# Low parts one block later, statistics redistributed, and the first tile spread over two images in a two-layer attention and convolution kernel

### What does this kernel compute?

```python
def _gn(v, G=32, eps=1e-5):
    g = v.reshape(B_, G, C_ // G, H_, W_)
    m = jnp.mean(g, axis=(2, 3, 4), keepdims=True)
    s = jnp.var(g, axis=(2, 3, 4), keepdims=True)
    return ((g - m) / jnp.sqrt(s + eps)).reshape(v.shape)

def _L0_conv_ref(x, w_qkv, w_out, b_out):      # 4 heads of 32
    q, k, v = split(einsum('bchw,oc->bohw', x, w_qkv))
    k = softmax(k, axis=-1)                    # over the pixels
    context = einsum('bhdn,bhen->bhde', k, v)
    out = einsum('bhde,bhdn->bhen', context, q)
    return einsum('bchw,oc->bohw', out, w_out) + b_out

x = x + _L0_conv_ref(_gn(x), w_qkv, w_out, b_out)
x = x + conv3x3(_gn(x), weight)
```

### What does the change do?

In image 0 the high part of a block stays in its block, and its low part is taken in the next block, behind the Gram addition. In block 0 alone the key product of the next block stands behind the first half of the transposes instead of ahead of it. The sixteen statistics of image 1 are dealt out as 2, 2, 1, 2, 1, 2, 1, 2, 1, 1, 1 over blocks 0 to 10 (before: 1, 1, 2 repeated over blocks 0 to 11), and its moments, mean and variance are taken earlier within their blocks. The first four statistics of image 2 move from blocks 12 to 15 of image 0 to blocks 0 to 3 of image 1, two statistics a block there. The windows of the first tile, made in blocks 6 to 12 of image 0, are made in blocks 6 to 15, and their high and low parts in blocks 0 to 2 of image 1. Four weights that only the chain needs are loaded by SyncE behind the image instead of by ScalarE ahead of it. In the last step the root of the second normalisation stands on VectorE ahead of one of the tile's operations (`outer`) instead of behind the unit. The event `split` is now two events, in the order that they had on each engine in the other images.

```diff
-FIRST_TILE = {6: [("differences", 0)], 7: [("far", 0), ("outer", 0)], 8: [("weighted", 0), ("high", 0, 0)],
-              9: [("near", 0), ("low", 0, 0)], 10: [("ends", 0), ("load_tile", 2), ("high", 0, 1)],
-              11: [("low", 0, 1), ("high", 0, 2)], 12: [("low", 0, 2)]}
+FIRST_TILE = {(0, 6): [("differences", 0)], (0, 7): [("outer", 0)], (0, 12): [("far", 0)], (0, 13): [("weighted", 0)],
+              (0, 14): [("near", 0)], (0, 15): [("ends", 0), ("load_tile", 2)],
+              (1, 0): [("high", 0, 0), ("low", 0, 0)], (1, 1): [("high", 0, 1), ("low", 0, 1)],
+              (1, 2): [("high", 0, 2), ("low", 0, 2)]}
+
+FIRST_STATS = (2, 2, 1, 2, 1, 2, 1, 2, 1, 1, 1, 0, 0, 0, 0, 0)
...
-    i, j = (q + 1, b + 4) if b < 12 else (q + 2, b - 12)
-    return [("stat", i, j), ("load_stat", BLOCKS * (i - 1) + j + 2)] if i < IMAGES else []
+    i, at = (q + 1, (b + 4,)) if b < 12 else (q + 2, (b - 12,))
+    if q == 1 and b < 4:
+        at = (2 * b, 2 * b + 1)
+    return [event for j in at for event in (("stat", i, j), ("load_stat", BLOCKS * (i - 1) + j + 2))] if i < IMAGES else []
...
     for b in range(BLOCKS):
-        out += [("key", b + 1), ("turn", b, 0), ("max", b + 1), ("evict", b, 0), ("exp", b + 1)]
+        out += {12: [("mean", 1), ("deviation", 1)], 13: [("variance", 1), ("eps", 1)]}.get(b, [])
+        out += [("key", b + 1), ("turn", b, 0)] if b else [("turn", b, 0), ("key", b + 1)]
+        out += [("max", b + 1), ("evict", b, 0), ("exp", b + 1)]
         out += [("gram", b - 1), ("add_gram", b - 1)] if b else [("add_cov", 0, 0)]
+        out += [("scale_key", 1)] if b == 14 else []
+        out += [("moments", 1)] if b == 11 else []
+        out += [("split_low", b - 1)] if b > HEAD_BLOCKS else []
         out += [("turn", b, 1), ("evict", b, 1)]
-        out += [] if b < HEAD_BLOCKS else [("split", b)]
+        out += [] if b < HEAD_BLOCKS else [("split_high", b)]
         out += moment_events(0, b) if b else []
-        out += {12: [("mean", 1), ("deviation", 1)], 13: [("variance", 1), ("eps", 1)], 14: [("scale_key", 1)]}.get(b, [])
         out += [("prepare", b - 1)] if 1 <= b < 6 else []
         out.append(("load", b + RING))
-        for _ in range(0 if b > 11 else 2 if b % 3 == 2 else 1):
+        for _ in range(FIRST_STATS[b]):
             j = next(pending)
             out += [("stat", 1, j), ("load_stat", j + 2)]
-        out += [("moments", 1)] if b == 11 else []
-        out += [("pivot", 2)] if b == 12 else []
-        out += stat_events(0, b) if b > 11 else []
-        out += FIRST_TILE.get(b, [])
-    return out + [("gram", BLOCKS - 1), ("add_gram", BLOCKS - 1), ("fold", 0, 0)]
+        out += FIRST_TILE.get((0, b), [])
+    out += [("gram", BLOCKS - 1), ("add_gram", BLOCKS - 1), ("split_low", BLOCKS - 1), ("fold", 0, 0), ("pivot", 2)]
+    return out
...
             chain(n)
-            out.extend(unit_events(next(units)))
-            out += [("root", p)] if n == 7 else []
+            beside = unit_events(next(units))
+            if n == 7:
+
+                beside.insert(beside.index(("outer", beside[0][1] // UNITS + 1)), ("root", p))
+            out.extend(beside)
...
-        out += [("add_gram", s), ("split", s)]
+        out += [("split_high", s), ("add_gram", s), ("split_low", s)]
...
         out += stat_events(q, b)
+        out += FIRST_TILE.get((q, b), [])
...
+            for dst, src in ((mask, head_mask), (wv_sb, w_value), (wq_sb, w_query), (wo_sb, w_out)):
+                sp.dma_start(dst[:, :], src).then_inc(chain_weights_loaded, 16)
...
-            for dst, src in ((gmat, group_mean), (b_sb, b_out), (wk_raw, w_key), (mask, head_mask), (wv_sb, w_value),
-                             (wq_sb, w_query), (wo_sb, w_out)):
+            for dst, src in ((gmat, group_mean), (b_sb, b_out), (wk_raw, w_key)):
```

More of the change, by code:

```diff
@@ L358, in build @@
         conv_weights_loaded = sem("conv_weights_loaded")
+        chain_weights_loaded = sem("chain_weights_loaded")
         constants_set = sem("constants_set")
@@ L669, in gram_product @@
                     pe.wait_ge(tap_sums_ready, q)
-                if q + 1 < IMAGES and b == (13 if q else 12):
+                if q + 1 < IMAGES and b == (13 if q else 11):
                     pe.wait_ge(dev_ready, q + 2)
-                if q == 0 and b == 13:
+                if q == 0 and b == 12:
                     pe.wait_ge(var_eps_ready, 2)
@@ L710, in chain @@
                 pe.wait_ge(chain_in, CHAIN * p + n + 1)
+                if p == 0 and n == 1:
+                    pe.wait_ge(chain_weights_loaded, 16 * 4)
                 if p + 1 == IMAGES:
@@ L762, in step @@
                         pe.wait_ge(moments_ready, at[0] + 1)
-                        pe.wait_ge(gram_added, BLOCKS * (at[0] - 1) + (12 if at[0] == 1 else 13))
-                        pe.wait_ge(cov_added, moments_before(at[0] - 1, 12))
+                        pe.wait_ge(gram_added, BLOCKS * (at[0] - 1) + (11 if at[0] == 1 else 13))
+                        pe.wait_ge(cov_added, moments_before(at[0] - 1, 10 if at[0] == 1 else 12))
                         column(MEAN, gmat[:, :], moments[:, 0:1]).then_inc(mean_done, 1)
@@ L767, in step @@
                         pe.wait_ge(var_in_ready, at[0] + 1)
-                        pe.wait_ge(gram_added, BLOCKS * (at[0] - 1) + (13 if at[0] == 1 else 14))
-                        pe.wait_ge(cov_added, moments_before(at[0] - 1, 13))
+                        pe.wait_ge(gram_added, BLOCKS * (at[0] - 1) + (12 if at[0] == 1 else 14))
+                        pe.wait_ge(cov_added, moments_before(at[0] - 1, 12 if at[0] == 1 else 13))
                         column(VAR, gmat[:, :], var_in[:, :]).then_inc(var_done, 1)
@@ L796, in _ @@
             head_moments(HEAD_BLOCKS - 1)
-            pe.wait_ge(weights_loaded, 16 * 7)
+            pe.wait_ge(weights_loaded, 16 * 3)
             pe.wait_ge(constants_set, CONSTANTS)
@@ L908, in step @@
                         evict(*at)
-                    elif what == "split":
+                    elif what == "split_high":
                         part_high(at[0])
@@ L1085, in fold @@
                     dve.wait_ge(chain_out, CHAIN * p + n)
+                if p == 0 and n == 2:
+                    dve.wait_ge(chain_weights_loaded, 16 * 4)
                 if n == 0:
@@ L1249, in step @@
                              "first_rows": first_rows, "last_row": last_row, "fold": fold, "root": root, "max": running_max, "add_gram": add_gram,
-                             "add_cov": add_moments, "split": part_low, "second": take_second, "pivot": pivot, "moments": take_moments,
+                             "add_cov": add_moments, "split_low": part_low, "second": take_second, "pivot": pivot, "moments": take_moments,
                              "deviation": take_deviation, "eps": take_eps, "scale_key": scale_key, "prepare": prepare_weights}
@@ L1276, in _ @@
             dve.wait_ge(ident_loaded, 16)
-            dve.wait_ge(weights_loaded, 16 * 7)
+            dve.wait_ge(weights_loaded, 16 * 3)
             take_deviation(0)
```

### Where does the old version spend its time?

How to read it: one execution, slowest core, us unless ns; L and a number is a source line. 1 busy time by engine, 2 the same in 40 slices (tenths; PEclk the granted TensorE clock), 3 DMA queues, 4 the chain that set the end, 5 groups by cost and what they waited for, 6 DMA issues and landing times.

```text
span 1768.7 us, 26600 instructions
## 1 busy us (share of the span) xinstructions
PE 1724.0 (97%) x9632; PEld 1391.3 (79%) x9632; DVE 1439.6 (81%) x2212; ACT 1060.6 (60%) x1752; POOL 80.7 (5%) x93
## 2 busy tenths in 40 slices
PE   7978999999999999999999999999999999999998
PEld 6756778888888888888888888888888788888665
DVE  5764688988888888888888888898888887878897
ACT  2655576666666666666666666666666556554332
POOL 1000000000000000000000000010000000000000
PEclk9988999999999999999999999999999999999999
DMA  7643366674676666576567657667466545555586
GB/s 291 214 158 103 101 213 202 199 241 151 215 244 196 187 218 203 195 224 208 182 220 221 210 180 222 202 198 233 161 209 217 176 141 175 173 159 150 168 242 167
DMA packets 68718, 343.55 MB, mean 194 GB/s; under 512 B 7664, under 2 KB 12016, under 8 KB 44272
## 3 DMA queue, kind: packets, MB, share of 16 engines
q1 hardware_dynamic: 58368, 275.34, 43.0%
q0 software_dynamic: 9072, 66.06, 18.5%
q10 hardware_dynamic: 1152, 0.46, 0.1%
HBM read 207.62 MB, written 133.17 MB: 193 GB/s over the span
## 4 chain that ended last, share of the span: by engine, by line
PE 92%; DVE 5%; ACT 1%; issue 1%; DMA 1%; SPq 0%; POOL 0%; DVEq 0%; ACTq 0%; POOLq 0%
PE conv_ps L577 15%; PE conv_ps L579 14%; PE conv_ps L578 14%; PE wide_ps L639 12%; PE gram_ps L678 12%; PE gram_ps L702 7%; PE wide_ps L648 6%; PE wide_ps L655 6%; PE conv_ps L625 2%; PE gram_ps L707 1%; DMA x_tile<-in_x 1%; PE conv_ps L591 1%; DVE e_block L1041 1%; DVE x_stats L975 1%; PE conv_ps L594 1%
## 5 line engine op out<-in xcount | busy, mean ns | idle before, releaser
L577 PE MATMUL conv_ps<-win_hi,wc_hi 128*128 128x512 f32 x1104 | 494.0, 447 | 0.0
L579 PE MATMUL conv_ps<-win_hi,wc_lo 128*128 128x512 f32 x1104 | 441.7, 400 | 0.0
L578 PE MATMUL conv_ps<-win_lo,wc_hi 128*128 128x512 f32 x1104 | 440.7, 399 | 0.0
L844 ACT ACTIVATE xt<-wide_ps 128x512 f32<-128x512 f32 x256 | 152.8, 597 | 450.5 <-PE wide_ps L648 449.1
L639 PE MATMUL wide_ps<-x_ring,wk_now 128*128 128x512 f32 x512 | 249.9, 612 | 14.2 <-ACT e_block L827 9.9
L678 PEld LDWEIGHTS gram_ps<-xt,et 128*128 128x128 f32 x2048 | 247.3, 191 | 13.9 <-issue 3.5
L577 PEld LDWEIGHTS conv_ps<-win_hi,wc_hi 128*128 128x128 f32 x1104 | 208.9, 189 | 57.1 <-issue 20.6
L578 PEld LDWEIGHTS conv_ps<-win_lo,wc_hi 128*128 128x128 f32 x1104 | 209.2, 190 | 56.0 <-issue 18.9
L678 PE MATMUL gram_ps<-xt,et 128*128 128x129 f32 x2048 | 250.1, 274 | 2.6 <-ACT et L847 1.5
L579 PEld LDWEIGHTS conv_ps<-win_hi,wc_lo 128*128 128x128 f32 x1104 | 208.6, 189 | 53.3
L872 ACT ACTIVATE win_hi<-points 128x1024 fp32r<-128x1024 f32 x184 | 196.3, 1067 | 86.3 <-DVE points L1187 77.5
(11 more groups left out here) (172 smaller groups left out, 2085.0 us busy)
## 6 DMA issues: line engine op xcount, KB each, us to landing
x_ring<-in_x SPq DMA_DIRECT2D x128, 512.0 KB, 9.1
out<-far_sum SPq DMA_DIRECT2D x63, 1024.0 KB, 6.2
out<-stage POOLq DMA_DIRECT2D x63, 1024.0 KB, 11.9
x_pair<-in_x SPq DMA_DIRECT2D x114, 512.0 KB, 5.7
x_tile<-in_x SPq DMA_DIRECT2D x48, 1152.0 KB, 5.4
x_tile<-in_x SPq DMA_DIRECT2D x16, 1088.0 KB, 5.0
x_tile<-in_x SPq DMA_DIRECT2D x4, 512.0 KB, 13.1
points<-in_x SPq DMA_DIRECT2D x3, 512.0 KB, 9.9
```

Of the source, the lines that this page charges most:

```text
L577: pe.matmul(ps_out, w_hi, m_hi, start=start, stop=False)
L578: pe.matmul(ps_out, w_hi, m_lo, start=False, stop=False)
L579: return pe.matmul(ps_out, w_lo, m_hi, start=False, stop=stop)
L844: act.activation(xt[:, s % 2, SUB * h:SUB * (h + 1), 1:GRAM], xt_ps.rearrange("n (s c) -> n s c", c=CH), ACT.Identity).then_inc(xt_ready, 1)
```

### How fast was the old version?

| | us |
|---|---|
| time, median of 3 (1766.33 to 1767.01) | 1766.8 |
| profiled execution, its own time | 1770.51 |
| its span | 1768.7 |
| TensorE busy | 1724.0 (97%) |
| VectorE busy | 1439.6 (81%) |
| ScalarE busy | 1060.6 (60%) |

### What was expected?

The prediction took the first image's pass to be bound by the order of waits, not one engine. Its terms, -19 + 3.5 - 1 = -16.5 us, gave 1750 us, between 1740 and 1760.

### Faster or slower?

The edit saved 1.3% of the run time.

| | before | after |
|---|---|---|
| median (us) | 1766.9 | 1743.2 |
| lowest to highest (us) | 1766.3 to 1767.7 | 1742.6 to 1744.5 |
| ratio to before, 95% interval | | 0.9867 (0.985 to 0.9884) |
| span of the profiled execution (us) | 1768.7 | 1741.9 |

The change takes 23.7 us off the time by the medians. The two profiled spans differ by 26.8 us; the profiled execution of the kernel before (1770.5 us) was itself 3.6 us above the median of its kernel, so part of the difference between the spans belongs to that one execution.

The account below looks back on a forecast made before the run.

Parts of the forecast that it names:

- VectorE's wait for ScalarE's high part was the brake: First image's last eight blocks: VectorE stands 28.0 us for high parts before low parts, starting the next running maximum late.
- The 9.2 us a block of the prediction: Key product at 78.67 us to image 1's first at 152.29 us: eight blocks take 73.6 us, 9.2 us each.
- moving tile work and statistics out of the blocks adds to it: First image's last eight blocks: work moved out, counted with the later low part in one 19 us gain.
- The 19 us of the eight blocks: First image's last eight blocks: 54.5 us instead of 73.6, a gain of 19 us.
- bubbles: Same eight blocks: about 1.2 us of waiting kept at each of three covariance products, and 3 us of others.
- The 3.5 us that the moved work was to cost in image 1's first blocks: Image 1's first blocks: VectorE gets three low parts and two more statistics, 6.4 us, 3.5 us of it felt.
- The moved root of the last step, forecast at 1 us: Near the end: the moved root should take about 1 us from the 2.1 us wait.
- nearly gapless at 5.25 us a block: Until the eighth key product: TensorE repeats a block every 5.25 us with almost no gaps.
- The way to the slower side: Blocks 0 to 7: VectorE waits on pair loads, chain stretches; 8 us gained, 13 lost, 1772 us; slower given 0.05.

### Why was the prediction right, and where its terms were off?

The main cause of the gain is the low part, taken one block later. With that alone the kernel took 1746.7 us, 0.9869 (0.9851 to 0.9886) of the kernel before; the whole change has 0.9867 (0.985 to 0.9884). The last eight blocks of image 0 ("the eight blocks" below) went from 73.8 to 54.0 us with it, and to 51.2 us with everything. The prediction of 1750 us, between 1740 and 1760, named this cause first, and the time of 1743.2 us lies in its range. The gain by the medians was 23.7 us where its sum had 16.5 us, because, by the profiled executions, each of its terms, and one that it left out, was missed to the same side. Its steps, one by one:

**That VectorE's wait for ScalarE's high part was the brake: right.** The chain of the kernel before, in these blocks (start, us, what):

```profile
86.88 1.30 DVE e_block L1041 x2
...
90.47 0.95 ACT x_parts L854
...
92.59 2.47 DVE x_stats L975 x4
95.05 1.12 DVE weighted L1173
96.18 1.22 DVE e_block L1041 x2
```

The running maximum (`e_block`) needs 1.30 us, then the chain goes through ScalarE to its high part at 90.47 us. VectorE may not go on until then; the statistics and the tile work behind the wait, 3.6 us, follow only now. So the next running maximum starts at 96.18 us, 9.3 us after the last, where TensorE needs 5.25 us. Both ends of the loop show among the waits of these eight blocks before (total us, times, longest):

```profile
DVE x_parts L1057 <- ACT x_parts L854: 23.0, 7, 5.0
ACT e_block L827 <- DVE e_block L1041: 17.4, 7, 5.3
```

After the change the first of them is no longer listed for these blocks, the second is down to 2.1 us, and from the third of these blocks on the chain is almost all TensorE's own.

The 9.2 us a block of the prediction is an average. The eight rounds before took 5.3 to 11.1 us, and one 16.7 us, in which the moments of image 1 (1.0 us of VectorE) stood behind the wait too and the clock fell. That round took 10.1 us with the low part alone and 8.2 us with the whole change.

The Trainium skill ("Perfetto Trace Analysis", section "Identifying the Most-Contended Engine") advises to optimise the engine with the highest occupancy first, and in "Optimization Strategy" to look for the gaps and have their dependencies start sooner. Here VectorE was busy 62% of the stretch (45.52 of 73.78 us), TensorE 78% by its matmuls and 61% by its weight loads, and no engine's work was the limit: the second advice fits the trace. The low part alone left VectorE nearly as much work as before (44.29 us) and took the stretch to 54.0 us.

**That moving tile work and statistics out of the blocks adds to it: wrong in this sense, that the two parts remove the same wait.** With the low part put back and all else changed, the eight blocks took 58.1 us: 15.7 us less than before, since less work stood behind the wait (a round of 6.9 us where one before took 9.3). With the low part alone they took 54.0 us, 19.8 us less. Together they gave 22.6 us, not 35.5. Beside the delayed low part the redistribution was worth about 3 us in the eight blocks and 1 us in the blocks ahead of them, where the new dealing of the statistics took the stretch from key product 2 to 8 from 33.3 to 32.4 us.

**The 19 us of the eight blocks: too small by 3.6 us.** The sum was 47.8 us of work and 6.6 us of bubbles (three waits of 1.2 us and 3 us of others); measured were 49.6 us of busy TensorE and 1.7 us idle. The work was 1.8 us more than forecast. The term that was mis-sized is the bubbles, by 4.9 us: 1.2 us of waiting at each covariance product were kept, and TensorE's weight loads waited for a low part once, for 0.2 us. The chain after the change shows the covariance product, from 97.15 us and 1.92 us long, directly ahead of the next key product at 99.07 us.

**The 3.5 us that the moved work was to cost in image 1's first blocks: 2.3 us against the kernel before, but 6.0 us against the low part alone.** The low part alone makes these blocks shorter as well (54.7 instead of 58.4 us; TensorE's wait at the first key product is 0.7 instead of 3.0 us, the clock 1.00 instead of 0.94), and the redistribution then lengthens them to 60.7 us. That the forecast came near 2.3 us is luck: it did not have the first effect, and it had the second too small. The chain of the whole change shows the place:

```profile
155.69 0.96 ACT win_hi L888
156.66 1.23 DVE win_lo L1210
158.12 0.30 DVE form_sum L1133
...
158.92 3.37 PE gram_ps L717 x16
```

The first tile's high and low part stand ahead of a step of the attention chain, and TensorE waits 3.0 us for that chain (1.2 us before) and then makes the covariance product in 3.37 us instead of 1.92 us. TensorE's waits, with the whole change and before (total us, times, longest):

```profile
PE gram_ps L717 <- DVE square_mean L1134: 3.0, 1, 3.0
...
PE gram_ps L702 <- DVE square_mean L1116: 1.2, 1, 1.2
```

The granted clock (0.97, 0.84, 0.85) of the stretches from 150 us on, in the whole change:

```profile
150.00:160.00 10.00, 6.33 (x39) 5.08 (x40) 6.00 (x13) 6.44 (x10) 0.00 (x0) 0.97 0.51 181
160.00:170.00 10.00, 9.06 (x65) 8.76 (x65) 5.57 (x16) 6.01 (x10) 0.55 (x1) 0.84 0.18 53
170.00:180.00 10.00, 10.00 (x42) 7.49 (x42) 7.17 (x12) 5.60 (x12) 0.00 (x0) 0.85 0.50 146
```

With the low part alone the clock stayed at 1.00 through these blocks:

```profile
155.00:165.00 10.00, 7.45 (x52) 6.11 (x50) 5.44 (x16) 4.11 (x7) 0.00 (x0) 1.00 0.44 148
165.00:175.00 10.00, 9.06 (x69) 8.21 (x68) 6.45 (x18) 7.25 (x13) 0.55 (x1) 1.00 0.32 104
```

With all of the change but the first tile, which was put back into image 0, they took 56.3 us, so the tile carries 4.4 of the 6.0 us; the rest was not tested alone. Hence the redistribution as a whole came out at nothing: on one chip the change without it took 1744.4 us and the whole change 1744.2 us. With the tile put back and the rest kept the kernel took 1741.6 us, 0.984 (0.9824 to 0.9857), the fastest of all; whether that beats the whole change was not measured on one chip.

**The moved root of the last step, forecast at 1 us: about 2 us.** Five profiles with the root at its new place took 1555.3 to 1556.0 us from image 1's block 5 to the end, three with the old place 1557.8 to 1558.0 us. TensorE's wait fell by 1.1 us (2.1 to 1.0), as forecast. The rest was not priced: after the longer wait the work behind it ran in part at half clock (0.57 and 0.58 in two stretches of 4 us behind it, against 0.81 and 0.76 after the change).

**Left out of the sum: the start.** The prediction took TensorE to be nearly gapless at 5.25 us a block up to the eight blocks, which would be 42 us for blocks 0 to 7; they took 45.8 us, so there was something to gain. The first key product came 1.4 us earlier and blocks 0 to 7 took 2.3 us less. Of this 1 us is the dealing of the statistics; the four weights that no longer stand ahead of the image may have given 0.9 us, which the spread of 31.3 to 32.8 us over five profiles does not settle. The order in block 0 shows no effect that stands out of this spread.

**The way to the slower side.** It said that pair buffers would not refill in time for two statistics a block. The wait exists (3.3 us of VectorE for pair loads in 44 to 205 us after the change, 0.4 us before), and the chain that ended last runs through two pair loads of 4.9 and 4.3 us there. Little of it is felt: the first two rounds of the eight blocks took 6.0 and 5.6 us (5.3 and 5.6 before), the next 5.3 us.

### What carries over to other kernels?

When an engine waits in order for a partner and other work stands behind the wait, all of that work is added to the round; taking the waited-for operand one round later removes the wait (here without a cost that the runs show), and clearing work away from behind the wait is a second remedy for the same loss, so their gains do not add. Work moved out of a stretch has to be priced in the stretch that receives it: here 3 us gained in one place and 1 us in another were lost again in the blocks that received the work (6.0 us, 4.4 of them with the tile that stood ahead of a dependent chain). A part that does the whole job is found by running it alone, not only by taking it away: with the low part taken away the kernel still had 0.9911 of the time before, and with the low part alone it already had 0.9869.

### What did the runs show of the hardware?

In the last eight blocks of image 0, 6.5 to 7.8 of the 22.6 us that the kernel before lost against the change were clock and not waiting. Four neighbouring windows of the kernel before show the order of things (window, length, busy time of TensorE's matmuls, its weight loads, VectorE, ScalarE and GpSimd, granted clock, DMA share, GB/s):

```profile
120.00:124.00 4.00, 2.15 (x20) 1.91 (x18) 3.86 (x6) 0.59 (x2) 0.00 (x0) 1.00 0.59 188
124.00:128.00 4.00, 1.78 (x8) 1.78 (x9) 2.16 (x4) 2.06 (x4) 0.00 (x0) 0.58 0.79 257
128.00:132.00 4.00, 2.00 (x10) 1.71 (x9) 0.81 (x1) 1.26 (x2) 0.00 (x0) 0.50 0.05 18
132.00:136.00 4.00, 3.11 (x5) 1.60 (x6) 3.19 (x10) 1.09 (x2) 0.00 (x0) 0.50 0.01 2
```

From 122.2 us on TensorE stood idle for 4.1 us, waiting for VectorE's Gram addition; behind that the granted clock is 0.50, the lower of its two levels (1.2 instead of 2.4 GHz), and the covariance product that ended the wait took 3.8 us instead of 1.92 us. The Trainium skill ("TensorE: Matmul & The Clock Gate", section "HAM oscillation — how this bites in real kernels") describes this for long waits on transfers: the work that follows one starts throttled. The trace agrees, here for a wait on VectorE. With the low part put back and the rest of the change kept this cost was not paid: TensorE still idled 7.6 of 58.1 us there, in waits of at most 2.9 us, at a granted clock of 1.00.

How much the clock costs differs between executions of one kernel. Fourteen more executions of the kernel before took 1766.1 us at a mean granted clock of 0.993 up to 1773.6 us at 0.987; the profiled one had 0.988 and took 1770.5 us. So the clock's share above is that of one execution, and on the median execution it may be some microseconds less.
